# Attention stage of a two-layer megakernel: half-array score matmuls paired across heads, half-width weighted sums, staging spread between reductions, and one merged stage behind attention

## The chip, the cores and the metric

The kernel runs on one core of a Trainium2 chip. The metric is the device time of one execution in microseconds. Engines are called TensorE (PE), VectorE (DVE), ScalarE (ACT), GpSimd (POOL) and SyncE (SP); PEld is the weight load of TensorE. The granted TensorE clock is given as a share of full speed (1.0 is 2.4 GHz, 0.5 is 1.2 GHz).

## What is computed

Two layers on 4096 rows of 256 numbers, each `x = x + s * silu(g)`. The change lies in layer 1: causal attention with 16 heads of 16 and ALiBi, its output projection, and the preparation of the lookup (PEER) that follows it.

```python
q = (x @ Wq + bq).reshape(Bb, Ss, H, HD)          # k, v likewise; H = 16, HD = 16, Ss = 4096
scores = jnp.einsum('bthd,bshd->bhts', q, k) / jnp.sqrt(HD) + alibi[None]
scores = jnp.where(causal[None, None], -jnp.inf, scores)
attn = jax.nn.softmax(scores, axis=-1)
out = jnp.einsum('bhts,bshd->bthd', attn, v).reshape(Bb, Ss, Dd)
s = out @ Wo + bo
...
sim = jnp.einsum('pbnhd,hkpd->pbnhk', xn @ wq.T, keys)   # then top-k, table_down, gelu, table_up
```

## The kernel before

Layer 0 and the projections of layer 1 (`l1_values`) come first and are nearly untouched. `l1_attention` works on pairs of heads, 8 pairs one after the other, in a hardware loop whose body holds two pairs. Keys (`ka`) and queries (`qa`) of a pair lie transposed: head 0 in partitions 0 to 63, head 1 in 64 to 127, each with 16 + 16 + 16 rows for the high and low halves of a 16-bit split and six special rows (bias, and the running maximum that is subtracted). Before the change each head has a `qa` of its own whose other half is zero, so that every score matmul runs over all 128 partitions.

Queries come in 8 blocks of 512 (`b`), each of 4 tiles of 128 (`a`). Per pair there are two kinds of work:

- **Chunks** (288 a pair): scores of one tile of 128 queries against 512 keys go to `sq` (two banks, matmul L1116, with a mask matmul L1119 on the diagonal), and VectorE reduces them to a maximum (L1070). When a block's last chunk is done, `stage_maxima` combines the maxima (L1047 to L1061), TensorE turns them (`turn`, L1159) and ScalarE writes them into `qa`'s special rows (`take_rows`, L1007). Chunks run `AHEAD` (76 chunks, 38 slots) ahead of the slots; those ahead of the first slot are the lead-in.
- **Slots** (144 a pair): scores of 256 keys against 512 queries of one head, transposed, go to `st` (two buffers; matmuls L1131, masks L1135), ScalarE takes the exponential into `pT` (L999), and every second slot four matmuls of 32 columns each, side by side in the array, sum the values weighted by `pT` into `o4` (`weighted`, L1151): a burst. After a block, ScalarE copies `o4` to `o_sb` (L1015), TensorE picks the rows (`pick`, L1167), VectorE divides (`normalise`, L1077 and L1078).

The order on every engine is written out by hand in the functions called `slot`: TensorE and VectorE do two chunks per slot. A matmul into `sq` waits for the reduction two chunks before it (`c_max`), a score matmul for the exponential two slots before it (`c_exp`), a burst for both heads' exponentials.

Behind attention come three blocks, each ended by a barrier: `transpose_rows` turns the result (L193, copies L201), `l1_output` projects it (L1244), adds the bias (L1255) and stores `s1` while ScalarE's queue loads both lookup tables (L1232), and `lookup_weights` loads `wq` and the keys and multiplies them (L1336, copies L1344). `lookup_experts` then runs over 32 tiles, in three overlapping steps per tile; the tables are first read in the third.

## Time and profile before

| | us |
|---|---|
| median of 3 runs (lowest, highest) | 4512.21 (4507.92, 4512.35) |
| profiled execution, its own time | 4514.92 |
| its span | 4513.2 |
| lead-in of attention | 749.6 to 806.0 |
| slots of attention | 806.0 to 2706.7 |
| stage behind attention | 2706.7 to 2798.1 |
| lookup | 2798.1 to 4513.2 |

Busy over the whole span: TensorE 3879.9 us (86%), VectorE 3405.1 (75%), ScalarE 2012.8 (45%), GpSimd 120.9 (3%). Matmuls are pipelined and their ends are modelled, so the distances between starts say more than busy times. In a timeline, a row gives start, length, engine, line, operation, tiles written and read, shape and count, and in brackets the idle time ahead of it with what ended it.

### The profile page before, as it was taken

What the parts mean: (1) busy time and instruction counts of PE and PEld (TensorE: products, weight loads), DVE (VectorE), ACT (ScalarE), POOL (GpSimd) and SP (SyncE); (2) the same over time, 40 slices, a digit from 0 to 9 for tenths busy, and PEclk for the clock granted to TensorE, in tenths of its full rate; (3) what the DMA queues carried; (4) which work ended last, traced back from release to release, by engine and by line L of the source; (5) the groups of instructions that cost most, each with busy time, mean ns of one, the idle gap of its engine ahead of it and who ended that gap; (6) DMA issues with size and microseconds to landing.
All of it is one profiled execution on the core that took longest, in us unless ns stands there. A gap on an engine that the chain in (4) does not pass through costs nothing. (4 is left out here: it accounts for less than half of the span.)

```text
span 4513.2 us, 89939 instructions
## 1 busy us (share of the span) xinstructions
PE 3879.9 (86%) x31231; PEld 2437.4 (54%) x31231; DVE 3405.1 (75%) x11060; ACT 2012.8 (45%) x2321; POOL 120.9 (3%) x142
## 2 busy tenths in 40 slices
PE   5899456999989998999899995589888898888988
PEld 4788342333333333333333334488777787777878
DVE  4122455877778787878787872999999999999995
ACT  2011121576666666666667660233433333333332
POOL 0200220000000000000000000000000000000000
PEclk8799777999999999999999996699989899898889
DMA  2588524001010101010101004000000000000000
GB/s 104 195 293 294 197 90 106 1 1 17 1 18 1 17 1 18 1 17 1 17 1 17 1 1 158 7 12 12 17 12 12 12 12 16 13 12 12 12 13 14
DMA packets 95356, 197.83 MB, mean 44 GB/s; under 512 B 16193, under 2 KB 75881, under 8 KB 81769
## 3 DMA queue, kind: packets, MB, share of 16 engines
q1 hardware_dynamic: 84448, 168.40, 12.1%
q0 software_dynamic: 4608, 12.59, 0.8%
q10 hardware_dynamic: 6048, 13.63, 0.8%
q8 instruction: 141, 2.31, 0.2%
q14 instruction: 111, 0.90, 0.1%
HBM read 154.74 MB, written 39.85 MB: 43 GB/s over the span
## 5 line engine op out<-in xcount | busy, mean ns | idle before, releaser
L1070 DVE TENSOR_REDUCE mxc<-sq 128x1 f32<-128x512 f32 (+2 forms) x2394 | 1441.0, 642 | 396.7 <-PE sq L1116 294.7
L999 ACT ACTIVATE pT<-st,abias_pair 128x1024 f32<-128x1024 f32 (+1 forms) x1159 | 1179.8, 1064 | 588.5 <-PE st L1131 441.4
L1116 PE MATMUL sq<-ka,qa 128*128 128x512 f16 (+2 forms) x2394 | 868.2, 373 | 98.7 <-DVE mxc L1070 33.4
L1116 PEld LDWEIGHTS sq<-ka,qa 128*128 128x128 f16 x2394 | 231.6, 97 | 932.2 <-DVE mxc L1070 814.9
L1131 PE MATMUL st<-qa,ka 128*128 128x512 f16 (+1 forms) x2318 | 680.1, 369 | 23.2 <-issue 22.9
L1151 PE MATMUL o<-pT,vpair 128*32 128x512 f32 (+1 forms) x4624 | 594.7, 584 | 0.0
L1529 PE MATMUL ps_up<-arena,G 128*128 128x256 f32 x2048 | 478.3, 397 | 25.1 <-DVE G L1703 25.1
L1488 PE MATMUL ps_down<-xh_t,arena 128*128 128x128 f32 x4096 | 471.7, 276 | 5.6 <-ACT G L1552 5.6
L1488 PEld LDWEIGHTS ps_down<-xh_t,arena 128*128 128x128 f32 x4096 | 465.6, 192 | 13.1 <-ACT G L1552 11.5
L1529 PEld LDWEIGHTS ps_up<-arena,G 128*128 128x128 f32 x2048 | 406.3, 200 | 87.6 <-DVE G L1703 28.5
L1577 ACT ACT_TABLE_LOAD x32 | 41.1, 1283 | 637.7 <-PE ps_up L1529 637.7
L1131 PEld LDWEIGHTS st<-qa,ka 128*128 128x128 f16 x2318 | 223.7, 101 | 167.5 <-issue 25.4
L1717 DVE TENSOR_TENSOR A<-rowX,iota 128x4096 f16<-128x4096 f16 x128 | 284.5, 2284 | 0.0
L1476 PE MATMUL ps_pick<-B,A 128*128 128x32 f16 x8192 | 239.7, 184 | 42.7 <-DVE G L1703 42.6
L1552 ACT ACTIVATE G<-ps_down 128x512 f32<-128x512 f32 x256 | 150.3, 597 | 243.6 <-PE ps_down L1488 243.2
L1476 PEld LDWEIGHTS ps_pick<-B,A 128*128 128x128 f16 x8192 | 230.2, 101 | 51.1 <-DVE G L1703 49.1
L1703 DVE TENSOR_TENSOR G<-ps_pick,G 128x512 f32<-128x512 f32 x256 | 173.3, 687 | 33.8 <-PE ps_pick L1476 29.2
L612 ACT ACTIVATE h<-ps_h,tab 128x128 f32<-128x128 f32 x160 | 45.8, 368 | 305.9 <-PE ps_h L540 305.9
L1151 PEld LDWEIGHTS o<-pT,vpair 128*32 128x32 f32 x4624 | 91.6, 108 | 142.5 <-ACT pT L999 86.4
L1559 ACT COPY steps<-rise 128x4096 f16<-128x4096 f16 x32 | 115.4, 3605 | 87.8 <-DVE rise L1654 87.8
L540 PEld LDWEIGHTS ps_h<-xe,w 128*128 128x128 f32 x1280 | 151.9, 195 | 4.2 <-DVE xe L578 2.3
L540 PE MATMUL ps_h<-xe,w 128*128 128x128 f32 x1280 | 152.4, 278 | 1.6 <-DVE xe L578 1.6
(250 smaller groups left out, 4290.2 us busy)
## 6 DMA issues: line engine op xcount, KB each, us to landing
w<-in_w SPq DMA_DIRECT2D x80, 1024.0 KB
kq<-halves SPq DMA_DIRECT2D x8, 1024.0 KB, 3.9
ka<-kq SPq DMA_DIRECT2D x54, 128.0 KB
qa<-kq SPq DMA_DIRECT2D x54, 128.0 KB
sorted_x<-blank SPq DMA_DIRECT2D x5, 1024.0 KB, 9.0
xs<-sorted_x SPq DMA_DIRECT2D x40, 128.0 KB
sorted_y<-y ACTq DMA_DIRECT2D x40, 128.0 KB, 1.7
x_rows<-in_x SPq DMA_DIRECT2D x4, 1024.0 KB, 9.8
```

Source lines behind the costliest of these rows:

```text
L540: last = mm(ps_h[b % 2][:, f // 4, (f % 4) * P:(f % 4 + 1) * P], w1[b][:, c, f * P:(f + 1) * P], xe[b % 2][:, c, :], start=(c == 0), stop= ...
L999: nc.scalar.activation(pT[s % 4][:, :, q0:], st[:, s % 2, :, q0:], ACT.Exp, bias=abias[u][:, hd, kt:kt + 1]).then_inc(c_exp.sem, 1)
L1070: nc.vector.tensor_reduce(mxc[:, hd, a, k:k + 1], sq[:, n % 2, 0:w], AXX, ALU.max).then_inc(c_max.sem, 1)
L1116: last = mm(sq[:, n % 2, 0:w], m.qa[uu][hd][:, q:q + P], m.ka[uu][:, k * QB:k * QB + w], start=True, stop=(k < b))
L1131: last = mm(st[:, s % 2, j, q0:], m.ka[u][:, kt * P:(kt + 1) * P], m.qa[u][hd][:, b * QB + q0:(b + 1) * QB], start=True, stop=(r < 0))
L1151: last = mm(o4[r:r + 32, q0:], m.vpair[u][:, GK * g + j, hd, :], pT[(s + hd) % 4][:, j, q0:], start=(g == 0), stop=(g == GK * b + 1))
L1476: last = mm(ps_p[g % 2][:, j, :], A[:, k, :], B[:, half, k, :], start=(half == 0), stop=(half == 1))
L1488: last = mm(ps_h[g % 2][:, j, :], m.down[:, c, g * HB + j, :], xh[:, c, :], start=(c == 0), stop=(c == CC - 1))
L1529: last = mm(ps_o[:, 0:C], G[:, j, :], m.up[:, j, :], start=(j == 0), stop=(j == JJ - 1))
L1552: nc.scalar.activation(G[:, g * HB:(g + 1) * HB, :], ps_h[g % 2][:, :, :], ACT.Gelu).then_inc(c_g.sem, 1)
L1703: v.tensor_tensor(part, ps_p[g % 2][:, :, :].rearrange("p t j -> p j t"), part, ALU.mult).then_inc(c_w.sem, 1)
L1717: last = v.tensor_tensor(A[:, k:k + P // 4, :].rearrange("p t (g r) -> p t g r", r=RL), rowX[:, k:k + P // 4, :].unsqueeze(2).broadcast_to ...
```

## The change

- Both heads share one `qa`; a score matmul, for `sq` and for `st`, reads only the partitions of its head (54 of them, from 0 or from 64). The mask on the diagonal becomes two matmuls over 64 partitions (`from_one`, `below_masked` and so on, built by GpSimd; the memsets of `ka` and `qa` go).
- The chunks of a block are ordered hd 1, 1, 0, 0, and a slot on TensorE is now: scores of the first key tile, one chunk, half a burst (256 of the 512 queries), scores of the second key tile, one chunk. The slot of one head always stands beside chunks of the other. `AHEAD` grows from 76 to 84.
- `stage_maxima` is cut into four steps, each behind one of the next block's first four reductions; two tensor_scalar become one scalar_tensor_tensor; `mxc` and `o_sb` get a second buffer; `turn` comes 5 slots after a block's last chunk instead of 1.
- `pick` runs in two halves at the ends of two slots, its reciprocal and its multiplication are apart from each other.
- `transpose_rows`, `l1_output` and `lookup_weights` become one block: transposes alternate with the projection, all loads are issued at its start, sums have four buffers instead of two. The down table is loaded in attention, the up table when the last transposes are copied; TensorE waits for both ahead of the third step of the lookup.

```diff
-AHEAD = 2 * QT * NQ + 12
+AHEAD = 2 * QT * NQ + 20
...
-    chunks = [(b, hd, a, k) for b in range(NQ) for hd in range(2) for a in range(QT) for k in range(b + 1)]
+    blocks = [[(a, k) for a in range(QT) for k in range(b + 1)] for b in range(NQ)]
+    chunks = [(b, hd, a, k) for b in range(NQ) for x in range(0, len(blocks[b]), 2) for hd in (1, 0)
+              for a, k in blocks[b][x:x + 2]]
...
-    COPY, PICK = 1, 6
+    COPY, PICK, TURN = 1, 4, 5
...
+            act.dma_start(*m.down_load).then_inc(m.tables_in, 16)
             with act.Fori(0, PAIRS // 2) as i:
...
-                    last = mm(sq[:, n % 2, 0:w], m.qa[uu][hd][:, q:q + P], m.ka[uu][:, k * QB:k * QB + w],
+                    used, half = slice(hd * ROWS, hd * ROWS + LO + HD), slice(hd * ROWS, (hd + 1) * ROWS)
+                    last = mm(sq[:, n % 2, 0:w], m.qa[uu][used, q:q + P], m.ka[uu][used, k * QB:k * QB + w],
                               start=True, stop=(k < b))
                     if k == b:
-                        last = mm(sq[:, n % 2, a * P:w], m.identb[:, :], m.after[:, :], start=False, stop=True)
+                        for y in range(2):
+                            last = mm(sq[:, n % 2, a * P:w], m.below_one[half, y, :], m.from_masked[half, y, :],
+                                      start=False, stop=(y == 1))
...
             def slot(i, u, s, began=True):
                 p, uu, n = where(2 * i + u, u, s, SLOTS)
                 x = AHEAD + 2 * s
-                if n % 2 == 0:
-                    maxima_scores(i, u, x, x + 1)
-                scores(p, uu, n)
+                scores(p, uu, n, 0)
+                maxima_scores(i, u, x, x + 1)
+                s0 = n - 3 - (n % 2 == 0)
+                if s0 >= 0:
+                    weighted(p, uu, s0, int(n % 2 == 0))
+                elif began:
+                    weighted(p - 1, 1 - uu, s0 + SLOTS, int(n % 2 == 0))
+                scores(p, uu, n, 1)
...
-                maxima_scores(i, u, x + 1 - n % 2, x + 2)
-                if n % 2 == 1:
-                    if n >= 2:
-                        weighted(p, uu, n - 3)
...
+                maxima_scores(i, u, x + 1, x + 2)
+                for part in range(2):
+                    done = block_before(n, PICK + part)
+                    if done and (began or not done[1]):
+                        pick(p - 1 if done[1] else p, done[0], c_rows.at(p, turns_until(n)), part)
...
+            turn(0)
+            pe.wait_ge(wo_in, 32)
+            for g in range(G):
+                if g + 1 < G:
+                    turn(g + 1)
+                project(g)
+            pe.wait_ge(keys_in, 32)
...
+            act.dma_start(*m.up_load).then_inc(m.tables_in, 16)
```

On TensorE, two slots inside a pair before (the register instruction ahead of a row computes the value that it waits for; `qa_0` and `qa_1` are the two heads' queries):

```order
L1151 MATMUL o<-pT,vpair 32x512 x4
L1114 REGISTER_ALU
L1116 MATMUL sq<-ka,qa_1 128x512
L1127 REGISTER_ALU
L1131 MATMUL st<-qa_0,ka 128x512 x2
L1114 REGISTER_ALU
L1116 MATMUL sq<-ka,qa_1 128x512
L1127 REGISTER_ALU
L1131 MATMUL st<-qa_1,ka 128x512 x2
L1114 REGISTER_ALU
L1116 MATMUL sq<-ka,qa_1 128x512
```

and two slots of the changed kernel, without a tile on the diagonal in the first:

```order
L1157 MATMUL st<-qa,ka 128x512
L1136 REGISTER_ALU
L1139 MATMUL sq<-ka,qa 128x512
L1184 MATMUL o<-pT,vpair 32x256 x4
L1157 MATMUL st<-qa,ka 128x512
L1136 REGISTER_ALU
L1139 MATMUL sq<-ka,qa 128x512
L1154 REGISTER_ALU
L1157 MATMUL st<-qa,ka 128x512
L1162 MATMUL st<-below_masked,from_one 128x128 x2
L1136 REGISTER_ALU
L1139 MATMUL sq<-ka,qa 128x512
```

Between two matmuls into `sq` there stands now one score matmul, or one score matmul and half a burst, instead of two score matmuls, nothing, or a whole burst.

On VectorE, the end of a block of chunks before:

```order
L1070 TENSOR_REDUCE mxc<-sq 128x1
L1046 REGISTER_ALU
L1047 TENSOR_REDUCE mx<-mxc 128x8
L40 REGISTER_ALU
L1049 ISA
L1049 TENSOR_SCALAR mx<-mx,start 128x4
L1049 ISA
L1049 TENSOR_SCALAR mx<-mx,start 128x4
```

and in the changed kernel:

```order
L1083 TENSOR_REDUCE mxc<-sq 128x1
L1055 REGISTER_ALU
L1056 TENSOR_REDUCE mx<-mxc 128x8
L1082 REGISTER_ALU
L1083 TENSOR_REDUCE mxc<-sq 128x1
L40 REGISTER_ALU
L1059 ISA
L1059 SCALAR_TENSOR_TENSOR mx<-mx,start 128x8
L1082 REGISTER_ALU
L1083 TENSOR_REDUCE mxc<-sq 128x1
```

Each staging step now has a reduction of the next block between itself and the step that it depends on.

On TensorE behind attention, where before there were three blocks with a branch at each border:

```order
L193 MATMUL att_ps<-ident,arena 128x128 x64
L186 UNCONDITIONAL_BRANCH
L1235 UNCONDITIONAL_BRANCH
L1244 MATMUL ps_o<-wo,attT 128x256 x64
L1217 UNCONDITIONAL_BRANCH
L1331 UNCONDITIONAL_BRANCH
L1336 MATMUL ps_wk<-keys,wq 128x64 x32
```

the changed kernel has one, of which this is the end:

```order
L1372 MATMUL att_turned<-ident,arena 128x128 x8
L1383 MATMUL ps_o<-wo,attT 128x256 x8
L1372 MATMUL att_turned<-ident,arena 128x128 x8
L1383 MATMUL ps_o<-wo,attT 128x256 x16
L1399 MATMUL att_turned<-keys,wq 128x64 x32
L1347 UNCONDITIONAL_BRANCH
```

The same matmuls stand there, with the transposes of a group ahead of the projection of the group before.

## Rows read from the trace of the kernel before

**Rows 1.** Busy us by stretch (count), clock, DMA share, GB/s: lead-in, then slots.

```profile
core 0: us, PE busy (x) PEld busy (x) DVE busy (x) ACT busy (x) POOL busy (x), PEclk, DMA share, GB/s
749.60:806.00 56.40, 40.10 (x116) 10.31 (x116) 43.90 (x89) 3.46 (x6) 0.00 (x0) 0.50 0.15 21
806.00:2706.70 1900.70, 1787.85 (x11072) 629.28 (x11070) 1491.43 (x2791) 1285.40 (x1355) 9.12 (x14) 0.99 0.05 8
```

**Rows 2.** Costliest groups of the page: busy, mean ns, idle before and its releaser.

```profile
L1070 DVE TENSOR_REDUCE mxc<-sq 128x1 f32<-128x512 f32 (+2 forms) x2394 | 1441.0, 642 | 396.7 <-PE sq L1116 294.7
```

**Rows 3.** Timeline: nine reductions of the lead-in, then two slots inside a pair.

```profile
774.64 5.77 DVE L1070 TENSOR_REDUCE mxc<-sq 128x1 f32<-128x512 f32 x9 [0.28 <-PE sq L1116]
...
1502.31 0.22 PE L1119 MATMUL sq<-after,identb 128*128 128x128 bf16 x1
...
1502.46 1.07 PE L1151 MATMUL o<-pT,vpair 128*32 128x512 f32 x8
...
1503.46 0.39 PE L1116 MATMUL sq<-ka,qa 128*128 128x512 f16 x1
...
1503.68 0.59 PE L1131 MATMUL st<-qa,ka 128*128 128x512 f16 x2
1503.88 2.18 DVE L1070 TENSOR_REDUCE mxc<-sq 128x1 f32<-128x512 f32 x4 [0.61 <-PE sq L1116]
...
1504.39 2.12 ACT L999 ACTIVATE pT<-st,abias_pair 128x1024 f32<-128x1024 f32 x2 [1.08 <-PE st L1131]
...
1505.50 1.06 PE L1151 MATMUL o<-pT,vpair 128*32 128x512 f32 x8
```

**Rows 4.** Timeline of TensorE: a burst of 256 columns and what follows it.

```profile
1281.55 0.64 PE L1151 MATMUL o<-pT,vpair 128*32 128x256 f32 x8
1282.12 0.39 PE L1116 MATMUL sq<-ka,qa 128*128 128x512 f16 x1
```

**Rows 5.** Timeline: what comes once per block (staging, turn, rows, pick, normalise).

```profile
1452.02 0.22 DVE L1047 TENSOR_REDUCE mx<-mxc 128x8 f32<-128x64 f32 x1
...
1453.21 0.62 DVE L1070 TENSOR_REDUCE mxc<-sq 128x1 f32<-128x128 f32 x2
...
1453.34 0.40 PE L1159 MATMUL misc<-ident,stage 128*128 128x128 f16 x4
...
1455.14 1.17 ACT L1007 COPY qa<-misc 6x512 f16<-6x512 f16 x2
...
1282.94 1.03 PE L1167 MATMUL misc<-pick,o_sb 128*128 128x34 f32 x8
1284.01 0.21 DVE L1077 RECIPROCAL rden<-misc 128x8 f32<-128x8 f32 x1 [0.44 <-PE misc L1167]
...
1284.36 0.29 DVE L1078 TENSOR_TENSOR arena<-misc,rden 128x128 f32 x1
```

**Rows 6.** Timeline of ScalarE: copies of the last block of two pairs, no jump between.

```profile
1052.71 0.59 ACT L1015 COPY o_sb<-o 128x512 f32<-128x512 f32 x1 [1.82 <-PE misc L1167]
...
1284.07 0.59 ACT L1015 COPY o_sb<-o 128x512 f32<-128x512 f32 x1 [1.60 <-PE misc L1167]
```

**Rows 7.** Timeline of the stage behind attention (SPq issues loads and stores).

```profile
2707.00 8.85 PE L193 MATMUL att_ps<-ident,arena 128*128 128x128 f32 x64 [2.00 <-PEq L952]
...
2716.73 0.39 SPq L1220 DMA_DIRECT2D wo<-in_wo  x1
...
2720.20 16.61 PE L1244 MATMUL ps_o<-wo,attT 128*128 128x256 f32 x64 [4.35 <-DMA bo<-in_bo]
...
2746.03 2.58 DVE L1255 TENSOR_TENSOR s_sb<-ps_o,bo 128x1024 f32<-128x1024 f32 x2 [14.86 <-DMA s<-s_sb]
...
2764.05 1.23 DVE L1255 TENSOR_TENSOR s_sb<-ps_o,bo 128x1024 f32<-128x1024 f32 x1 [2.23 <-PE ps_o L1244]
...
2782.46 13.92 PE L1336 MATMUL ps_wk<-keys,wq 128*128 128x64 f32 x64 [18.44 <-DMA iota<-in_iota]
...
2798.08 18.38 SPq L1437 DMA_DIRECT2D xs_t<-xgT  x3
```

**Rows 8.** Timeline of TensorE: a full burst at granted clock 0.5.

```profile
1045.74 1.74 PE L1151 MATMUL o<-pT,vpair 128*32 128x512 f32 x8
```

More of the change, by code:

```diff
@@ L885, in l1_attention @@
     pT = [t.sb(f"pT{b}", [P, GK, QB]) for b in range(4)]
[L886 to L887 removed]
+    o_sb = [t.sb(f"o_sb{b}", [P, QB]) for b in range(2)]
+    mxc = [t.sb(f"mxc{b}", [P, 2, QT, NQ]) for b in range(2)]
     mx = t.sb("mx", [P, 2, QT])
@@ L1139, in weighted @@
-            def weighted(p, u, s):
+                used, half = slice(hd * ROWS, hd * ROWS + LO + HD), slice(hd * ROWS, (hd + 1) * ROWS)
+                if j == 0:
+                    if g == 0 and hd == 0:
+                        pe.wait_ge(c_rows.sem, c_rows.at(p, b + 1))
+                    pe.wait_ge(c_exp.sem, c_exp.at(p, s - 1))
+                kt = GK * g + j
+                r = kt - QT * b
+                last = mm(st[:, s % 2, j, q0:], m.ka[u][used, kt * P:(kt + 1) * P],
+                          m.qa[u][used, b * QB + q0:(b + 1) * QB], start=True, stop=(r < 0))
@@ L1141, in weighted @@
+                if r >= 0:
+                    w = (r + 1) * P - q0
+                    for y in range(2):
+                        last = mm(st[:, s % 2, j, q0:q0 + w], m.from_one[half, y, :], m.below_masked[half, y, QB - w:],
+                                  start=False, stop=(y == 1))
+                if j == GK - 1:
+                    last.then_inc(c_st.sem, 1)
+            def weighted(p, u, s, part):
                 b, g, _ = slots[s]
                 q0 = QB // 2 if g == GK * b + 1 else 0
-                pe.wait_ge(c_exp.sem, c_exp.at(p, s + 2))
+                split = g < GK * b + 1
+                if part and not split:
+                    return
+                lo, hi = (part * QB // 2, (part + 1) * QB // 2) if split else (q0, QB)
+                if part == 0:
+                    pe.wait_ge(c_exp.sem, c_exp.at(p, s + 2))
@@ L1421, in stages, with run @@
         return i < NT, 1 <= i <= NT, 2 <= i <= NT + 1, i + 1 < NT, i >= 3
-    def run(eng, step):
-        for i in range(3):
+    def run(eng, step, first=0):
+        for i in range(first, 3):
             step(i, True)
@@ L1532, in _ @@
             sims(0)
-            run(pe, step)
+            for i in range(2):
+                step(i, True)
+            pe.wait_ge(m.tables_in, 32)
+            run(pe, step, 2)
         @block.scalar
```

307 lines of the change are left out of this document (173 added, 134 removed).

## Prediction

> **What bounds the kernel now.** I read the busy times by stretch first, then the costliest groups, then the timeline of single slots. The attention stretch is 1900.7 us of the 4513.2 us span and holds nearly all that the change touches; in it VectorE is busy 1491.4 us (78%) and ScalarE 1285.4 us (68%), at a granted TensorE clock of 0.99 [rows 1]. VectorE's largest group, the reduction of sq, sat idle 396.7 us, of which 294.7 us ended with TensorE's matmul into sq [rows 2]: VectorE is fed by TensorE and often waits for it. TensorE's busy time there (1787.9 us) says less, since its ends are modelled; the starts say what it needs.
>
> Two slots of 3.04 us stand in [rows 3]. The weighted sum (L1151) starts at 1502.46, 0.15 us after a 128-column mask matmul. At 0.22 us per 512 columns (1503.46 to 1503.68) that mask streams 0.05, so 0.10 us is the change to the other array shape. The next matmul into sq starts 1.00 us after the burst did, and VectorE's reduction 0.42 us after that. Nine reductions side by side take 5.77 us: 0.645 us is VectorE's own pace. Per two slots TensorE must start eight matmuls of 512 columns (four for scores, four for maxima) and one burst: 8 x 0.215 + 1.10 = 2.82 us, where VectorE needs 4 x 0.645 = 2.58. With sq in two buffers neither runs ahead. Walking through two slots from a matmul into sq at 0: reductions start at 0.43 and 1.08; the third and fourth matmuls into sq start at 1.29 and 1.78 (the fourth waits for the second reduction, which ends at 1.72, plus 0.06); the burst starts at 2.1 and the next matmul into sq at 3.09. So 1.545 us a slot, by TensorE's order and the wait on sq together; the row has 3.04. A pair of heads is 144 slots, 222.5 us; measured 231.4 us (copies of o_sb at 1052.71 and 1284.07, a pair without the loop's jump) [rows 6]. What comes once per block (turn, pick, staging, minus shorter diagonal chunks) is thus 8.9 us a pair, 1.1 us a block.
>
> **The change part by part.**
> *Half-array scores, paired.* Both heads now share qa, one in partitions 0 to 53, the other in 64 to 117, and each score matmul uses one half. In every slot a score matmul of one head stands beside a maxima matmul of the other (order of the chunks: hd 1, 1, 0, 0; AHEAD and the pairs are multiples of four). If two halves stream together, a couple costs between 0.215 us (wholly together) and 0.43 (one after the other). The trace of before has no half-height matmul. The nearest row is the burst, whose four quarter-width matmuls run side by side (eight of mean 0.6 us in 1.07) [rows 3]; I take 0.24.
> The Trainium skill (TensorE: Matmul & The Clock Gate, Part 3: Packing small matmuls — row/col tiling) says that matmuls on different row groups start some 4 ns apart; no run here shows it yet, and by it a couple would be 0.22 and the slot below 0.01 us shorter.
>
> *Half bursts.* A burst of 256 columns takes 0.57 us to the next matmul (1281.55 to 1282.12) [rows 4], with 0.10 ahead of it 0.67. Two of them are 1.34 where one full burst was 1.10: +0.24 us per two slots, paid for feeding VectorE evenly.
> The row shows a price of some 0.24 us for each burst's change of shape and back. The Trainium skill (TensorEngine Tiling (Array Packing), Tiling Modes, Key Properties) has it that a change of tiling mode drains TensorE, and this speaks against the change: bursts double, and turn and pick, of full height, become such changes among half-height matmuls. By that rule three more changes per block would come, 3 x 0.24 x 64 = 46 us; the trace agrees on the burst and has nothing on half height. The sum goes without it; the upper bound per block below holds it.
>
> *The new slot.* Call B the start of the slot's first matmul into sq. The couple takes 0.24 and the half burst 0.67, so the second couple starts at B + 0.91. Its reduction starts 0.43 later at B + 1.34 and ends at B + 1.98. The next slot's first matmul into sq waits for the reduction of B's chunk, which runs behind that of the chunk before (ended B - T + 1.98) and takes 0.645, plus 0.06: T = 2.69 - T, so T = 1.345 us. TensorE alone needs 0.24 + 0.67 + 0.24 = 1.15, VectorE 1.29. ScalarE's exponential (two take 2.12 us [rows 3]) must end before st comes round two slots later: (1.34 + 1.06 + 0.08) / 2 = 1.24. So VectorE and the wait on sq end last, with 0.055 us of starving. Bounds: 1.29 (burst no cost to VectorE) to 1.40 (a couple of 0.35). The extra mask matmul per diagonal tile hides behind VectorE; where that cover is gone, see the second rival.
>
> *Per block.* Before, staging held VectorE from 1452.02 to 1453.21, turn 0.40 on TensorE, take_rows 1.17 on ScalarE, pick 1.03 on TensorE, normalise 0.21 + 0.29 [rows 5]: 3.6 us with 0.5 for ScalarE's delay, of which 1.1 net showed. After, staging is four single instructions of about 0.2 between reductions (0.8, no waits), pick two halves of 0.6 with 0.2 of slack each (0.8), turn 0.4, normalise 0.5, ScalarE 0.5, less 0.7 for shorter diagonal chunks: 2.3 if all add. But VectorE has less slack to hide them in, so I take 1.9, two thirds more than before's 1.1; bounds 1.1 and 3.0. A pair is 144 x 1.345 + 8 x 1.9 = 208.9 us against 231.4, and 8 pairs give **-180 us**. Ends: 144 x 1.29 + 8.8 = 194.6 gives -294; 144 x 1.40 + 24 = 225.6 gives -46. The jump of the loop stays.
>
> *Lead-in.* AHEAD grows by 8 chunks, 8 x 0.645 = +5.2 us at the start; three blocks there no longer stop for staging and turn (1.2 us of it each, and as much on VectorE): -6. I count nothing. The fewer memsets on GpSimd lie beside TensorE's work and give nothing. The table for the down projection now loads inside attention, one issue on ScalarE's queue and 4.2 MB in a stretch whose DMA share is 0.05 [rows 1]: nothing waits for it there.
>
> *Stage behind attention.* Before it runs from 2707.00 to 2798.08, 91 us: transposes 8.85; then wo is only issued at 2716.73 and TensorE starts 2720.20; projection 16.61 for half of it; then VectorE waits 14.86 us for a store that shares the queues with 8.4 MB of tables; keys 13.92 after 18.44 us of waiting for their loads [rows 7]. Merged: wo lands 3.5 us after the start while the first transposes run; 8 groups of 1.1 (transposes) + 3.46 (the last group's 2.23 + 1.23) to 4.15 (16.61 / 4) for the projection = 36 to 42; keys 13.9, loaded by then; copies and barrier 3: 57 to 63 us. I take **-33 us**; bounds -20 (stores still late) and -40. SP issues the loads for the keys and the constants before the first sum exists, so no store stands behind them. The up table is issued some 40 us into the stage and should land near its end (half of the 8.4 MB that before were in flight from 2720 to about 2766); its first reader is the third step of the lookup, and a step there is 1715 / 32 = 53 us, so the moved wait costs nothing.
>
> Sum: -180 - 33 = -213 against the profiled execution's 4514.9 us, which lies 2.7 us above the median of the runs: **4300 us**.
>
> **Rivals.**
> *VectorE never starves.* Per-block work fits gaps and T is 1.29: -294 - 33, 4185 us. For it: VectorE's whole busy time is 1491 us, so up to 409 us of idling are there [rows 1]. Against: the wait on sq is still two deep.
> *The halves run one after the other.* The change then doesn't do what it says. Each couple costs 0.43, and TensorE alone needs 0.86 + 0.67 = 1.53 us a slot, as much as now; it is then TensorE that ends last, and the doubled masks count: per block 16 for maxima at 0.05 and 8 for scores at 0.08 = 1.5 us, 64 blocks, +98; less 33 for the stage and 30 for staging off the path: +35, **4545 us, slower**. It decides from couples of about 0.40 on. For: a wait on sq stands between the two matmuls of each couple. Against: the burst's matmuls do run side by side.
> *The clock falls.* In the lead-in, where TensorE is fed at VectorE's pace, the granted clock is 0.50 (1.2 GHz) [rows 1], and a full burst then takes 1.74 instead of 1.07 us [rows 8]. Attention after has fewer streamed columns per us. At 0.5 a slot is 2 x 0.43 + 2 x 0.43 + 0.24 = 1.96: +0.32 x 1152 - 33 = +335, 4850 us. Against: in the lead-in TensorE has nothing but one matmul for each reduction to do, while in the slots scores and bursts still stand between, as they did where the clock was 0.99.
>
> **How the numbers follow.** Forecast 0.70, VectorE never starving 0.14, halves in turn 0.11, clock 0.03, no visible change (parts cancel) 0.02. The range takes the forecast's own ends, cut where both bounds would have to fall together, and the first rival: 4185 to 4440; 0.16 and the forecast's tails lie outside. Within 0.2% (9 us) a measurement of this kernel can't tell from no change. Faster 0.83, same 0.04, slower 0.13 (halves in turn mostly, the clock, and a little of the forecast's upper tail).
>
> **What would show it.** Right: matmuls into st and sq of one slot starting within 0.05 us of each other; 1.3 to 1.4 us from burst to burst; VectorE near 88% busy in attention; copies of o_sb some 209 us apart over a pair without the jump; the stage behind near 60 us, with no wait for stores. Wrong: starts 0.2 us apart inside a couple (halves in turn), VectorE idle more than 0.1 us a slot behind TensorE (bursts dearer than 0.67), ScalarE waited for by st (exponentials last), or a granted clock under 0.95 in attention.

## Result

The changed kernel takes 4307.82 us (median of 4 runs, 4298.87 to 4310.02) against 4510.16 us before (4 runs, 4507.92 to 4512.35): a ratio of 0.9543, 95% interval 0.9531 to 0.9554. It is faster by 202 us in the medians; the profiled run, at 4298.87 us the lowest of the four, is 216 us below the profiled run of before.

The busy times by stretch of the changed kernel (us from start to end and length, then PE, PEld, DVE, ACT, POOL busy with counts, granted clock, DMA share, GB/s): ahead of attention, lead-in, slots, stage behind, lookup.

```profile
0.00:743.50 743.50, 531.31 (x2957) 434.67 (x2957) 270.98 (x833) 126.66 (x314) 76.26 (x96) 0.85 0.54 193
743.50:798.60 55.10, 46.09 (x153) 14.84 (x153) 45.28 (x92) 3.47 (x6) 0.00 (x0) 0.50 0.13 20
798.60:2530.40 1731.80, 1658.82 (x16214) 658.24 (x16213) 1442.05 (x2728) 1327.42 (x1355) 9.08 (x14) 0.98 0.07 11
2530.40:2586.40 56.00, 45.73 (x256) 41.07 (x256) 16.55 (x20) 6.76 (x11) 0.00 (x0) 0.88 0.67 234
2586.40:4297.20 1710.80, 1453.46 (x16832) 1304.78 (x16832) 1580.73 (x7329) 592.64 (x638) 17.36 (x32) 0.89 0.04 13
```

Against the stretches of before [rows 1, 7]: slots 1900.7 to 1731.8, **-168.9**; stage behind 91.4 to 56.0, **-35.4**; lead-in -1.3; ahead of attention 749.6 to 743.5, -6.1; lookup 1715.1 to 1710.8, -4.3. The sum is -216.0, the difference of the spans.

The group that answers to [rows 2], from the costliest groups of the page:

```profile
L1083 DVE TENSOR_REDUCE mxc<-sq 128x1 f32<-128x512 f32 (+2 forms) x2402 | 1457.3, 641 | 314.5 <-PE sq L1139 169.8
```

The reduction is as long as before (641 ns); its idle time behind TensorE's matmul fell from 294.7 to 169.8 us. VectorE was not made faster, it is fed earlier. That line names one matmul only. The same group in the slots of attention alone, before and then changed, shows the mask matmul on the diagonal (L1119, now L1143) too:

```profile
L1070 DVE TENSOR_REDUCE mxc<-sq 128x1 f32<-128x512 f32 (+3 forms) x2322 | 1400.0, 644 | 361.3 <-PE sq L1116 285.7 <-PE sq L1119 37.2 <-issue 19.3
L1083 DVE TENSOR_REDUCE mxc<-sq 128x1 f32<-128x512 f32 (+3 forms) x2324 | 1412.5, 642 | 281.6 <-PE sq L1139 164.2 <-PE sq L1143 82.3 <-issue 8.2
```

Behind the matmul itself VectorE idles 121.5 us less; behind the mask, which is two matmuls now, 45.1 us more.

The timeline of two slots inside a pair (start, length, engine, line, operation; TensorE, VectorE and ScalarE, without weight loads) answers to [rows 3]:

```profile
1158.17 0.64 PE L1184 MATMUL o<-pT,vpair 128*32 128x256 f32 x8
...
1159.20 2.48 DVE L1083 TENSOR_REDUCE mxc<-sq 128x1 f32<-128x512 f32 x4 [0.21 <-PE sq L1139]
1159.24 2.23 ACT L1006 ACTIVATE pT<-st,abias_pair 128x1024 f32<-128x1024 f32 x2 [0.46 <-PE st L1157]
1159.37 0.64 PE L1184 MATMUL o<-pT,vpair 128*32 128x256 f32 x8
1159.94 0.39 PE L1157 MATMUL st<-qa,ka 54*128 54x512 f16 x1
1159.95 0.39 PE L1139 MATMUL sq<-ka,qa 54*128 54x512 f16 x1
1160.41 0.39 PE L1157 MATMUL st<-qa,ka 54*128 54x512 f16 x1
1160.55 0.39 PE L1139 MATMUL sq<-ka,qa 54*128 54x512 f16 x1
1160.86 0.64 PE L1184 MATMUL o<-pT,vpair 128*32 128x256 f32 x8
1161.43 0.39 PE L1157 MATMUL st<-qa,ka 54*128 54x512 f16 x1
1161.44 0.39 PE L1139 MATMUL sq<-ka,qa 54*128 54x512 f16 x1
...
1161.94 1.11 ACT L1006 ACTIVATE pT<-st,abias_pair 128x1024 f32<-128x1024 f32 x1 [0.46 <-PE st L1157]
```

Three things are to be seen. A couple starts within 0.01 us (1159.94 and 1159.95, 1161.43 and 1161.44), unless the matmul into sq waits for a reduction (1160.41 and 1160.55). From a half burst to the score matmul behind it it is 0.57 us (1159.37 to 1159.94). And two slots take 2.70 us, from one pair of exponentials (1159.24) to the next (1161.94), where they took 3.04. Over all of attention the most frequent time from an exponential to the second one behind it is 2.69 us, and 3.14 before, so the two slots of [rows 3] are among the quicker ones of that kernel.

ScalarE's timeline has the copies of o_sb that answer to [rows 6]; the first two lie one pair apart, the third lies behind a jump of the loop (all of them, those of [rows 6] too, are copies of a pair's first block, six exponentials into it, not of its last):

```profile
1025.25 0.58 ACT L1022 COPY o_sb<-o 128x512 f32<-128x512 f32 x1
...
1234.96 0.58 ACT L1022 COPY o_sb<-o 128x512 f32<-128x512 f32 x1
...
1454.75 0.58 ACT L1022 COPY o_sb<-o 128x512 f32<-128x512 f32 x1
```

A pair takes 209.7 us inside the loop's body (231.4 before) and 219.8 across the jump. The timeline around that jump:

```profile
1234.64 0.38 PE L1157 MATMUL st<-qa,ka 54*128 54x512 f16 x1
...
1244.21 0.60 PE L1157 MATMUL st<-qa,ka 54*128 54x512 f16 x1 [9.09 <-issue]
...
1244.86 1.08 PE L1184 MATMUL o<-pT,vpair 128*32 128x256 f32 x8
```

TensorE stands for 9 us, and the half burst behind the stop takes 1.08 us instead of 0.64: it runs at the lower clock.

Of the stage behind attention the timeline shows wo issued at the start, one wait for the loads, the projection in groups of 16 matmuls, and the keys, which answer to [rows 7]:

```profile
2531.71 0.39 SPq L1350 DMA_DIRECT2D wo<-in_wo  x1
...
2536.38 1.97 PE L1372 MATMUL att_turned<-ident,arena 128*128 128x128 f32 x8 [2.68 <-DMA bo<-in_bo]
...
2544.36 3.62 PE L1383 MATMUL ps_o<-wo,attT 128*128 128x256 f32 x16
...
2572.92 7.25 PE L1399 MATMUL att_turned<-keys,wq 128*128 128x64 f32 x64
```

No sum waits for a store any more, and the keys take 7.25 us where they took 13.92: TensorE comes to them without the 18.44 us of waiting, and the granted clock of the stage is 0.88 instead of 0.70.

### The profile page after: what moved, and what is told of

Read it like the earlier page. It is cut to its first block and busy times, and to the rows that moved or that the text cites. A ratio compares the mean times of both kernels' runs of the same rounds, so it can differ in the third digit from the quotient of the medians.

```text
span 4297.2 us, 100170 instructions
## 1 busy us (share of the span) xinstructions
PE 3735.4 (87%) x36411; PEld 2453.6 (57%) x36411; DVE 3355.6 (78%) x10999; ACT 2056.9 (48%) x2322; POOL 102.7 (2%) x142
## 5 line engine op out<-in xcount | busy, mean ns | idle before, releaser
L1083 DVE TENSOR_REDUCE mxc<-sq 128x1 f32<-128x512 f32 (+2 forms) x2402 | 1457.3, 641 | 314.5 <-PE sq L1139 169.8
L1006 ACT ACTIVATE pT<-st,abias_pair 128x1024 f32<-128x1024 f32 (+1 forms) x1159 | 1228.5, 1067 | 396.5 <-PE st L1157 249.8
L1139 PE MATMUL sq<-ka,qa 54*128 54x512 f16 (+2 forms) x2402 | 862.5, 377 | 47.4 <-DMA qa<-in_qspec 25.2
L1157 PE MATMUL st<-qa,ka 54*128 54x512 f16 (+1 forms) x2318 | 797.3, 375 | 55.3 <-issue 24.1
L1184 PE MATMUL o<-pT,vpair 128*32 128x256 f32 x8728 | 703.5, 394 | 2.2
L1157 PEld LDWEIGHTS st<-qa,ka 54*128 54x128 f16 x2318 | 203.3, 93 | 625.5 <-issue 479.9
L1139 PEld LDWEIGHTS sq<-ka,qa 54*128 54x128 f16 x2402 | 218.2, 93 | 182.5 <-DVE mxc L1083 124.0
L1184 PEld LDWEIGHTS o<-pT,vpair 128*32 128x32 f32 x8728 | 173.2, 108 | 239.1 <-issue 223.5
L1162 PE MATMUL st<-below_masked,from_one 64*128 64x128 bf16 (+1 forms) x1040 | 157.6, 247 | 0.0
L1143 PE MATMUL sq<-from_masked,below_one 64*128 64x128 bf16 x1094 | 152.9, 222 | 0.0
```

The lines of the kernel that those rows point to most:

```text
L1006: nc.scalar.activation(pT[s % 4][:, :, q0:], st[:, s % 2, :, q0:], ACT.Exp, bias=abias[u][:, hd, kt:kt + 1]).then_inc(c_exp.sem, 1)
L1083: nc.vector.tensor_reduce(mxc[b % 2][:, hd, a, k:k + 1], sq[:, n % 2, 0:w], AXX, ALU.max).then_inc(c_max.sem, 1)
L1139: last = mm(sq[:, n % 2, 0:w], m.qa[uu][used, q:q + P], m.ka[uu][used, k * QB:k * QB + w], start=True, stop=(k < b))
L1143: last = mm(sq[:, n % 2, a * P:w], m.below_one[half, y, :], m.from_masked[half, y, :], start=False, stop=(y == 1))
L1157: last = mm(st[:, s % 2, j, q0:], m.ka[u][used, kt * P:(kt + 1) * P], m.qa[u][used, b * QB + q0:(b + 1) * QB], start=True, stop=(r < 0))
L1162: last = mm(st[:, s % 2, j, q0:q0 + w], m.from_one[half, y, :], m.below_masked[half, y, QB - w:], start=False, stop=(y == 1))
```

## Experiments

All are the changed kernel with the edit shown. "Stretch" is the time from ScalarE's first to its last exponential in the profiled run, which holds only attention's slots; it does not move with the few us by which the stretch ahead differs between runs (in these twelve kernels, whose code ahead of attention is the same, the lead-in starts between 742.9 and 752.4 us).

| run | median us | ratio to before, 95% interval | stretch us | pair without a jump us |
|---|---|---|---|---|
| before | 4510 | 1 | 1894.2 | 231.4 |
| changed kernel | 4307.82 | 0.9543 (0.9531 to 0.9554) | 1724.9 | 209.7 |
| e1 chunks in the same half | 4458.20 | 0.9883 (0.9866 to 0.9899) | 1881.1 | 225.1 to 235.8 |
| e2 whole bursts | 4499.12 | 0.9976 (0.9964 to 0.9987) | 1917.4 | 233.0 to 237.0 |
| e3 staging in one | 4404.81 | 0.9768 (0.9752 to 0.9784) | 1803.9 | 216.2 to 227.3 |
| e4 pick in one | 4302.46 | 0.9536 (0.9521 to 0.9552) | 1722.5 | 209.3 |
| e5 table behind | 4310.18 | 0.9560 (0.9540 to 0.9580) | 1724.1 | 209.3 |
| e6 half reductions | 4259.63 | 0.9443 (0.9426 to 0.9460) | 1685.2 | 204.5 |
| e7 four pairs a body | 4291.72 | 0.9509 (0.9493 to 0.9525) | 1701.0 | 209.3 to 209.7 |
| e8 no loop | 4250.74 | 0.9426 (0.9406 to 0.9446) | 1674.8 | 208.0 |
| e9 burst last | 4275.40 | 0.9474 (0.9458 to 0.9490) | 1698.0 | 206.1 |
| e10 burst last, half reductions | 4186.97 | 0.9283 (0.9268 to 0.9299) | 1613.4 | 195.6 to 196.0 |
| e11 burst last, no loop | 4233.21 | 0.9385 (0.9369 to 0.9400) | 1657.6 | 206.0 |
| e12 turn earlier | 4299.31 | 0.9536 (0.9520 to 0.9551) | 1721.7 | 209.1 |

### e1: does the gain come from the halves streaming together?

```diff
-              for x in range(0, len(blocks[b]), 2) for hd in (1, 0)
+              for x in range(0, len(blocks[b]), 2) for hd in (0, 1)
```

> Within each pair of chunks the order of the heads is turned round (head 0 first), so that the score matmul of a slot stands beside a chunk of the same head, in the same half of the array; nothing else is changed. Theory (the two halves stream together, and that is most of the gain): a couple of matmuls into st and sq now runs one after the other, 0.43 us instead of 0.24; starts inside a couple lie about 0.2 us apart; TensorE needs 0.86 + 0.67 = 1.53 us a slot and ends last; two slots take about 3.06 us instead of 2.69, a pair without the jump some 236 us instead of 209.7, and the whole some 8 x 27 = 210 us more than the changed kernel: about 4510. Rival (the gain comes from the order of the work, the half bursts and the spread staging, the halves run in turn anyway): two slots stay at 2.69, the whole within 10 us of 4308.

Measured: +150 us in the median, +156 in the stretch, three quarters of what the theory said; the rival is out by far. Two slots in the timeline of TensorE:

```profile
1153.15 0.64 PE L1184 MATMUL o<-pT,vpair 128*32 128x256 f32 x8
...
1153.72 0.39 PE L1157 MATMUL st<-qa,ka 54*128 54x512 f16 x2
1153.95 0.62 PE L1139 MATMUL sq<-ka,qa 54*128 54x512 f16 x2
...
1154.50 0.64 PE L1184 MATMUL o<-pT,vpair 128*32 128x256 f32 x8
1155.08 0.39 PE L1157 MATMUL st<-qa,ka 54*128 54x512 f16 x1
1155.30 0.38 PE L1139 MATMUL sq<-ka,qa 54*128 54x512 f16 x1
...
1156.03 0.64 PE L1184 MATMUL o<-pT,vpair 128*32 128x256 f32 x8
```

In the same half a matmul into sq starts 0.22 us behind its score matmul (1155.08 to 1155.30); over the slots of attention the median distance from a score matmul to a matmul into sq that starts next behind it is 0.226 us here and 0.055 in the changed kernel. Two slots are 2.88 us (1153.15 to 1156.03). That it is not 3.06 has its reason in the first two rows: two score matmuls, of this slot and of the next one, start together at 1153.72 (in the other half each), although a matmul into sq stands between them in the program. So half of the pairing comes back across the border of the slots. Part of the 156 us is clock: its mean over the stretch is 0.96 instead of 0.98. The pair least touched by that took 225.1 us, 15.4 more than in the changed kernel, 123 us over eight pairs.

### e2: are the half bursts needed?

```diff
...
-                s0 = n - 3 - (n % 2 == 0)
-                if s0 >= 0:
-                    weighted(p, uu, s0, int(n % 2 == 0))
-                elif began:
-                    weighted(p - 1, 1 - uu, s0 + SLOTS, int(n % 2 == 0))
+                s0 = n - 3
+                if n % 2 == 1 and s0 >= 0:
+                    weighted(p, uu, s0)
+                elif n % 2 == 1 and began:
+                    weighted(p - 1, 1 - uu, s0 + SLOTS)
```

> The weighted sum goes back to one burst of 512 columns in every second slot; all else is as in the changed kernel. Theory (a whole burst keeps TensorE from the sq matmuls longer than two buffers last, so VectorE starves, and that is what the half bursts are for): the two slots take 0.24 + 1.10 + 0.24 + 0.24 + 0.24 = 2.06 us on TensorE, but between the sq matmul ahead of the burst and the one behind it lie 0.24 + 1.10 us, VectorE falls idle for some 0.4 us behind each, and two slots take about 3.1 us instead of 2.69: 576 x 0.4 = 230 us more, about 4540, nothing left of the pairing. Rival (each burst's change of shape, 0.24 us, is what counts, and VectorE is limited by its own 4 x 0.645 = 2.58): two slots take 2.6 us, 576 x 0.09 = 50 us less, about 4255.

(`weighted` then sums all 512 columns in one call.) Measured: +191 us in the median, the theory's direction and most of its 230. Its timeline (TensorE, VectorE, ScalarE):

```profile
1163.51 2.12 ACT L1006 ACTIVATE pT<-st,abias_pair 128x1024 f32<-128x1024 f32 x2 [1.08 <-PE st L1157]
...
1164.29 0.39 PE L1139 MATMUL sq<-ka,qa 54*128 54x512 f16 x1 [0.39 <-DVE mxc L1083]
...
1165.29 1.07 PE L1180 MATMUL o<-pT,vpair 128*32 128x512 f32 x8
1166.29 0.39 PE L1157 MATMUL st<-qa,ka 54*128 54x512 f16 x1
1166.29 0.60 PE L1139 MATMUL sq<-ka,qa 54*128 54x512 f16 x2
...
1166.71 2.12 ACT L1006 ACTIVATE pT<-st,abias_pair 128x1024 f32<-128x1024 f32 x2 [1.08 <-PE st L1157]
1166.74 1.89 DVE L1083 TENSOR_REDUCE mxc<-sq 128x1 f32<-128x512 f32 x3 [0.63 <-PE sq L1139]
```

VectorE stands 0.63 us behind the burst, and TensorE then 0.39 us behind VectorE, since sq is two deep: each waits for the other once in two slots, and these take 3.20 us (1163.51 to 1166.71). With whole bursts the slots take longer than before the change (a stretch of 1917.4 us against 1894.2; part of that is clock, 0.97 in the mean against 0.99); what is left of the gain is the stage behind. Neither part is worth much without the other: e1 gives back 156 and e2 192 of the 169 us that attention had gained.

### e3 and e12: staging in one piece

```diff
-                    since = n - chunks_end[b - 1] if b else n
-                    if since < 4 and (b or x >= CHUNKS):
-                        stage_maxima(pp if b else pp - 1, (b - 1) % NQ, since)
+                    if n + 1 == chunks_end[b]:
+                        for step in range(4):
+                            stage_maxima(pp, b, step)
...
-    COPY, PICK, TURN = 1, 4, 5
+    COPY, PICK, TURN = 1, 4, 4
```

> The four staging steps stand directly behind a block's last reduction again, each waiting for the one before it, and the transposes of the maxima come 4 slots after the block's last chunk instead of 5 (with 5 VectorE would wait for transposes that stand behind its own next reductions). Theory: VectorE loses the waits between the steps, 1.2 us on its queue instead of 0.8, and as sq is only two deep TensorE cannot make up for it: +0.4 to +1.2 us a block, 64 blocks, 25 to 75 us more than the changed kernel: 4333 to 4383. Rival (VectorE has 17% of idle time in attention, the steps fit into it): within 10 us of 4308.

> Only the second edit of the run with staging in one piece: the transposes of the maxima come 4 slots after a block's last chunk instead of 5, staging stays spread. Theory (that edit is harmless and the 97 us of that run were the staging in one piece): within 10 us of 4308. Rival (the earlier transposes meet a pick or stop TensorE for the staging): part of the 97 us, 4330 or above.

e12 has only the last edit and is within its bound (4299.31). So the 97 us of e3 (79 in the stretch) belong to the staging: the direction is the theory's, the size is above its upper end of 75. The stretch of e3 from the view of busy times by stretch:

```profile
806.00:2616.90 1810.90, 1701.34 (x16213) 668.96 (x16211) 1464.77 (x2726) 1331.27 (x1355) 9.09 (x14) 0.95 0.06 11
```

The clock is 0.95, so about a tenth of the stretch ran at the lower level, against 0.98 in the changed kernel. In a pair in which it did not fall, between the copies of the third block at 1304.68 and 1519.26, it took 214.6 us, where the changed kernel takes 209.4 between the same copies: 5.1 us, 0.6 a block, which over eight pairs is 41 us and inside what was expected. The other 38 lie in pairs in which the clock fell; why it fell there, these runs do not tell.

### e4: pick in one piece

```diff
-                for part in range(2):
-                    done = block_before(n, PICK + part)
-                    if done and (began or not done[1]):
-                        pick(p - 1 if done[1] else p, done[0], c_rows.at(p, turns_until(n)), part)
+                done = block_before(n, PICK + 1)
+                if done and (began or not done[1]):
+                    for part in range(2):
+                        pick(p - 1 if done[1] else p, done[0], c_rows.at(p, turns_until(n)), part)
```

> Both halves of the pick stand at the end of one slot again (four matmuls of full height more in that slot, none in the slot before). Theory: TensorE has 0.2 us of slack a slot, so each half hides 0.2 of its 0.6 us; in one piece it hides 0.2 once: +0.2 us a block, 64 blocks, about +13 us, at most +26 if VectorE also starves behind it: 4321 to 4334. Rival (the pieces are covered either way, or the second change of shape costs as much as is gained): within 10 us of 4308.

Measured: 4302.46 us, a pair 209.3 us instead of 209.7. The rival holds: cutting the pick in two is worth nothing.

### e5: the table behind attention again

```diff
-            act.dma_start(*m.down_load).then_inc(m.tables_in, 16)
             with act.Fori(0, PAIRS // 2) as i:
...
+            act.dma_start(*m.down_load).then_inc(m.tables_in, 16)
             for g in range(G):
                 copy_turned(act, nc.scalar.copy, g, 1)
```

> The table for the down projection (4.2 MB) is loaded at the start of the stage behind attention instead of inside attention; all else is as in the changed kernel. Theory (the stage of before was long because tables shared the queues with its loads and stores): the table takes some 18 us of the 16 engines at the 234 GB/s that the stage moves now, wo and the keys land later by part of it, and the stage grows from 56 us to 66 to 74: 4318 to 4326. Rival (the gain of the stage came from having one block and loads issued at its start; who else is on the queues does not matter as long as nobody waits for a store): the stage stays at 56 us, the whole within 10 us of 4308.

In the timeline the first transposes wait for the loads:

```profile
2546.57 1.97 PE L1371 MATMUL att_turned<-ident,arena 128*128 128x128 f32 x8 [13.80 <-DMA bo<-in_bo]
```

13.80 us instead of 2.68. From the first transpose to the first matmul of the lookup it is 67.6 us, against 57.3 in the changed kernel (54.7 to 56.8 in the eleven other experiments): +10.3 or a little more, at the lower end of the theory. The medians differ by 2 us only (runs of 4308.91 to 4320.43 and of 4298.87 to 4310.02); the profile shows the 10 in their place. The table was issued by ScalarE and bo by SyncE. The Trainium skill (DMA: Bandwidth & Descriptors, Issuing engines are not separate DMA queues) says that transfers run on the same 16 engines whichever engine issues them; the trace agrees, by those 11 us.

### e6, e9 and e10: what ends last in a slot?

The prediction's recurrence has VectorE and the wait on sq last, at 1.345 us a slot. e6 makes VectorE cheaper (it leaves half of the scores away from the diagonal out of the maxima):

```diff
                     w = (a + 1) * P if k == b else QB
+                    lo = 0 if k == b else QB // 2
...
-                    nc.vector.tensor_reduce(mxc[b % 2][:, hd, a, k:k + 1], sq[:, n % 2, 0:w], AXX,
+                    nc.vector.tensor_reduce(mxc[b % 2][:, hd, a, k:k + 1], sq[:, n % 2, lo:w], AXX,
...
-    start = (slope[:, None] * (_np.arange(NQ) * QB) / MSCALE).astype(f32)[again]
+    start = (slope[:, None] * (_np.arange(NQ) * QB) / MSCALE - 60.0 / MSCALE).astype(f32)[again]
```

> A reduction away from the diagonal reads only the last 256 of a chunk's 512 columns, so half of these scores are left out of the maxima; for that the constant that is subtracted is raised by 60. The matmuls are unchanged. VectorE's 0.645 us a chunk becomes about 0.4. Theory (VectorE and the wait on sq end last in a slot, ScalarE is next): a slot falls from 1.345 us to 1.24 (ScalarE's exponential and its round trip through st), a pair from 209.7 us to about 195, the whole by 8 x 15 = 120 us to about 4190; if TensorE were next, to 1.15 a slot and about 4100. Rival (TensorE's own order is what ends last already): a slot stays above 1.32 and the whole within 30 us of 4308.

Measured: -48 us in the median, a pair 204.5 us where the theory has 195. Two slots of its timeline (one line was added, so lines are numbered one higher):

```profile
1152.06 2.14 ACT L1006 ACTIVATE pT<-st,abias_pair 128x1024 f32<-128x1024 f32 x2 [0.50 <-PE st L1158]
...
1153.22 0.39 PE L1158 MATMUL st<-qa,ka 54*128 54x512 f16 x1 [0.17 <-ACT pT L1006]
...
1153.62 0.64 PE L1185 MATMUL o<-pT,vpair 128*32 128x256 f32 x8
1153.73 0.42 DVE L1084 TENSOR_REDUCE mxc<-sq 128x1 f32<-128x256 f32 x1 [0.19 <-PE sq L1140]
1154.19 0.39 PE L1158 MATMUL st<-qa,ka 54*128 54x512 f16 x1
...
1154.70 2.26 ACT L1006 ACTIVATE pT<-st,abias_pair 128x1024 f32<-128x1024 f32 x2 [0.50 <-PE st L1158]
```

With VectorE at 0.42 us a chunk two slots still take 2.64 us, only 0.06 less. The rows show a chain that does not touch VectorE: exponential, then the first score matmul into the buffer that came free (1153.22), the half burst behind it (1153.62), the second score matmul (1154.19), the next exponential (1154.70). In the changed kernel, in the rows shown under the result, the same chain is 1159.24, 1160.41, 1160.86, 1161.43, 1161.94: with an exponential of 1.11, its steps are 0.06, 0.45, 0.57 and 0.51, together 2.70. But there the 0.45 has a wait for VectorE in it: the matmul into sq at 1160.55 can start only behind the second of the four reductions from 1159.20, which ends at 1160.49, and in e6 the same step is 0.40. So in the rows of the changed kernel VectorE and the wait on sq still end last, by 0.06 us in two slots, and the chain through st, 2.64 by itself, stands right behind them. The next two runs take the half burst out of that chain:

```diff
                 maxima_scores(i, u, x, x + 1)
-                s0 = n - 3 - (n % 2 == 0)
-                if s0 >= 0:
-                    weighted(p, uu, s0, int(n % 2 == 0))
-                elif began:
-                    weighted(p - 1, 1 - uu, s0 + SLOTS, int(n % 2 == 0))
                 scores(p, uu, n, 1)
...
                 maxima_scores(i, u, x + 1, x + 2)
+                s0 = n - 3 - (n % 2 == 0)
+                if s0 >= 0:
+                    weighted(p, uu, s0, int(n % 2 == 0))
+                elif began:
+                    weighted(p - 1, 1 - uu, s0 + SLOTS, int(n % 2 == 0))
```

> In a slot on TensorE the half burst stands behind the second couple instead of between the two couples; nothing else is changed. Theory (the round trip through a buffer of st ends last: in the changed kernel the exponentials start 1.10 and 1.59 us apart by turns, which is exponential 1.11, to the score matmul 0.06, to the half burst 0.45, to the second score matmul 0.57, to the next exponential 0.51, together 2.70 us for two slots): the round trip loses the half burst and is some 2.0 to 2.2 us; then VectorE with sq two deep ends last, which is fed less evenly now: couples 0.24 apart and then 0.88 to the next slot give (0.06 + 0.88 + 1.075 + 0.645) / 2 = 1.33 us a slot. Two slots take 2.66 us instead of 2.70, 576 x 0.04 = 23 us less, about 4285; down to 4240 where VectorE is never late (2.58). Rival (VectorE ends last now and the even feeding by the half burst between the couples is what keeps it busy): two slots take 2.8 us or more, 4365 or above.

> As the run before, and the reductions away from the diagonal read only 256 of 512 columns (half of these scores are left out of the maxima; the constant that is subtracted is raised by 60), as in the run with half reductions, which took 4260. Theory (there the round trip through st held the slot at 2.64 us for two): with the half burst out of the round trip and VectorE at 0.41 us a chunk, only TensorE's own 1.15 us a slot and ScalarE's 1.06 to 1.11 are left: two slots 2.3 us, 576 x 0.34 = 195 us less than 4260, about 4065. Rival (something else held that run): within 30 us of 4260.

e9: -32 us in the median, -27 in the stretch, where 23 were expected; the rival (2.8 us or more for two slots) is out. With VectorE cheap as well (e10) the same move gives 73 us more than e6 has. That shows the chain through st as a second limit next to VectorE's: taking VectorE's time away alone gives 40 us of stretch, moving the burst alone 27, both together 112. It does not show that the chain was the one that ended last before the move. The 27 fit VectorE and sq just as well: e9's theory has them last behind the move, at 2.66 for two slots, and among the two-slot times of e9 below 3 us 2.67 is the most frequent, where the changed kernel has 2.69. The size in e10 was wrong, 73 instead of 195, and the waits of attention (engine, what it waits for: us in total, times, longest) show why. First e9, then e10:

```profile
ACT pT L1006 <- PE o L1184: 381.5, 473, 3.1
PEld st L1157 <- ACT pT L1006: 279.5, 616, 1.6
PEld sq L1139 <- DVE mxc L1083: 214.3, 633, 1.1
```

```profile
DVE mxc L1084 <- PE sq L1140: 466.4, 973, 2.3
PEld st L1158 <- ACT pT L1006: 404.3, 780, 1.9
ACT pT L1006 <- PE o L1185: 299.6, 473, 3.1
```

An exponential now waits for the burst that empties its buffer of pT (four of them): the burst has left the chain through st and stands in one through pT. I had left that wait out. VectorE in e10 has 466 us of waiting and is not what ends last.

### e7, e8 and e11: the jump of the loop

e7 puts four pairs into the loop's body, e8 writes all eight out; e8's edit on TensorE:

```diff
-            with pe.Fori(0, PAIRS // 2) as i:
-                for u in range(2):
-                    for s in range(LEAD, LEAD + SLOTS):
-                        slot(i, u, s)
+            for p in range(PAIRS):
+                for s in range(LEAD, LEAD + SLOTS):
+                    slot(p // 2, p % 2, s)
```

The same is done on VectorE and ScalarE; in e7 the loop stays and its body has four pairs.

> The hardware loop of attention has four pairs of heads in its body instead of two, on TensorE, VectorE and ScalarE: one jump is left of three. Theory (a jump costs what a pair across it takes more than a pair inside: 10.1, 12.4 and 14.1 us; the engines stand still and TensorE comes back at the lower clock): the first and the third go, 24 us less, about 4284. Rival (the longer body has to be fetched as it runs and costs as much elsewhere): within 10 us of 4308.

> The eight pairs stand one behind another without a loop on TensorE, VectorE and ScalarE; waits compare with constants where the loop had registers. Theory: all three jumps go, 10.1 + 12.4 + 14.1 = 37 us less, about 4271; the register instructions that go too were hidden and give nothing. Rival (the register instructions ahead of each wait stood in the way of issuing): a slot falls below 1.33 us too, and the whole below 4255. Second rival (code that runs once is slower to come than code that runs again): the gain is missing, within 10 us of 4308 or above.

e7: the stretch is 23.9 us shorter, as expected (24); the median shows 16, and in the profiled run the lookup, which is not touched, takes 14 us more than in the changed kernel's (1722.6 and 1708.1 from its first matmul). e8: the stretch of e8 from the view of busy times by stretch:

```profile
809.60:2484.40 1674.80, 1637.77 (x16191) 645.68 (x16190) 1431.55 (x2713) 1328.34 (x1353) 9.09 (x14) 1.00 0.07 11
```

50 us shorter, the mean clock 1.00, and every pair takes 208.0 us. The three jumps (37) and 1.7 us for each of eight pairs (13) make up the 50. That the pair itself got shorter is for the first rival, if less than it said; which of the removed register instructions did it was not tried.

> The half burst behind the second couple (4275 alone) and the eight pairs without a loop (4251 alone) together. Theory (two separate costs, the round trip through st in every slot and the three jumps): the gains add, 33 + 57 = 90 us under 4308, about 4218. Rival (without the loop the waits against constants had already shortened the same round trip, so part of one gain is in the other): 4230 to 4250.

4233.21 us, the fastest kernel that computes everything, 74.6 us below the changed one. The theory's 4218 is missed; the rival (4230 to 4250) holds. A pair takes 206.0 us without the loop and 206.1 with it, so the 1.7 us a pair that e8 saved are not there a second time once the burst stands last.

## Why the prediction was right, and where it was not

- **Couple, 0.24 us.** Right: starts 0.01 us apart, and in the other order of heads 0.22 (e1). The Trainium skill (TensorE: Matmul & The Clock Gate, Part 3: Packing small matmuls — row/col tiling) has some 4 ns; the rows, at 0.01 us, agree.
- **Half burst, +0.24 us per two slots, paid for even feeding.** Right: 0.57 to the next matmul, and e2 shows what whole bursts cost.
- **Sum, -213.** The profiled run is 216 us faster, but 10 of these come from code that the change does not touch, and this is luck; lead-in, slots and stage give -205.6, the medians -202.
- **Slot, 1.345 us.** Right (2.70 for two in the rows, 2.69 most often), and VectorE with the wait on sq is what mostly ends last: in 686 of 1148 slots the first matmul into sq starts as a reduction lets it go (some 0.06 us behind its end), in 490 the score matmul beside it starts as an exponential does, and in 311 of these both. The bursts come 1.20 and 1.49 us apart by turns (1158.17, 1159.37, 1160.86), as the recurrence T = 2.69 - T allows, which fixes only the sum of two slots.
- **ScalarE's way through st.** This term was mis-sized: "(1.34 + 1.06 + 0.08) / 2 = 1.24". Summed as there, from the exponential's end to the next one's start, it had 0.08 + 0.91 + 0.43 = 1.42 us; e6, where VectorE does not hold it up, has 0.05 + 0.40 + 0.57 + 0.51 = 1.53, and an exponential alone is 1.11, not 1.06. So it is 1.32, not 0.105 us a slot behind VectorE but 0.025, and e6 gained 48 us where 120 were expected from the 1.24.
- **VectorE's own pace, 0.645 us.** This was misread. The nine reductions of [rows 3] are not side by side: they start 0.59 to 0.83 us apart and wait for sq in between. Four side by side take 2.48 us (1159.20), three 1.89 (e2), so one more costs some 0.60. VectorE alone needs 1.20 us a slot, not 1.29, and starves 0.14 us a slot, not 0.055; the recurrence hardly moves, as it follows two reductions to the end of the second (1.29 by the rows). The first rival by this pace would be some 4080 us, not 4185; either way it did not come, and with a reduction of 0.42 us the slot is still 1.32 (e6).
- **Signs of being wrong.** Two of the four came, though the forecast held. VectorE idled more than 0.1 us a slot behind TensorE: (164.2 + 82.3) / 1152 = 0.21, by the shorter pace, by the masks, and by what comes once per block; the bursts are not dearer than 0.67. And score matmuls waited for ScalarE, in the 490 slots above.
- **Masks on the diagonal.** They were to hide behind VectorE. They do not wholly: VectorE idles 82.3 us behind them, 37.2 before. What that costs in time no run separates; it lies in the per-block figure.
- **Per block, 1.9 us.** The number is right, (209.7 - 144 x 1.35) / 8 = 1.9, by a choice between 1.1 and 3.0 whose parts did not all hold. Spreading the staging is worth 0.6 a block (e3), cutting the pick nothing (e4); the prediction had counted both. The 1.1 of before is too high, since its slots are mostly 1.57 and not 1.545 us: (231.4 - 72 x 3.14) / 8 = 0.7. What the changes of shape around turn and pick cost (the 46 us in the prediction) no run separates.
- **Attention -180.** -168.9: a pair fell by 21.7 us instead of 22.5, which is 6 us over eight, and the jumps, which were to stay as they were, add 3 (10.1, 12.4 and 14.1 us where before they were 11.3, 12.3 and 10). The lower clock behind a jump lasts 10.2, 17.1 and 20.5 us now, 6.8, 10.2 and 6.8 before; in the 11.3 and 12.3 some 1.5 us each belong to the border of two pairs in the body, where the clock before fell for 3.4 us and now does not. VectorE is 83% busy (1442.05 of 1731.80), not 88: the staging's instructions take 47.6 us where they took 67.5, but most of the 49 us less is that single instructions overlap with their neighbours (VectorE's groups add up to 1491 us, and to 1499 before).
- **Lead-in.** Nothing counted, -1.3 measured.
- **Stage behind, -33.** -35.4. Projection and transposes take 4.33 us a group (2544.36 to 2548.69), 35 for eight, just under the 36 to 42; the keys 7.25, not 13.9, since the clock there is no longer at its lower level; in return TensorE waits 2.68 us for the loads. The table inside attention is worth 10 us of the 35 (e5); that the rest comes from merging the blocks and issuing the loads early is read from the rows, no run takes it back. The tables of before had landed by 2745, not 2766 (the second was issued at 2720.55 and took 24.4 us); the up table now lands at 2581.9, ahead of the stage's end, as forecast.
- **Clock.** The third rival did not come: 0.98 in attention, and the lower level only in the 10 to 20 us behind each jump.
- **Not predicted.** -6 ahead of attention and -4 in the lookup need no effect of the change: between kernels that are alike there the first varies by 9.5 us, and the lookup, from its first matmul, lies between 1707 and 1723.
- **Halves in turn.** The second rival decides from 0.40 us for a couple; e1, where they do run in turn within a slot, comes to 4458 and not to 4545, because couples form across the border of slots.

## What to carry to other kernels

When two engines feed each other through two buffers, pairing work and cutting the long piece that stands between are one change: measured apart, each looked worth nearly everything or nearly nothing, depending on which was left. Walk every ring of buffers through the schedule (here sq, st and pT) with the distances between starts before naming the one that ends last, and take a wait for another engine out of a chain before comparing it; sq and st lay 0.025 us a slot apart (1.345 and 1.32), and pT took over as soon as both were relieved (e10). An engine's pace is read from rows in which it waits for nothing. A long loop body should be tried without the loop: three jumps cost 37 of 1725 us here, in the stop and in the lower clock behind it.

## What was not expected of the hardware

- A matmul in one half of the array starts ahead of one in the other half that stands before it in the program: in e1 two score matmuls start at 1153.72 and the matmul into sq between them at 1153.95.
- At the loop's three jumps TensorE stands 9.1, 7.2 and 7.9 us, and behind the first it runs a half burst in 1.08 us instead of 0.64. Without a loop the same instructions come with no such stop, although none of them runs twice.
- The mean granted clock in attention was 0.95 to 0.97 in e1, e2 and e3, against 0.98 in the changed kernel and 1.00 without jumps. In the first three it also fell inside pairs, away from the jumps; the runs do not tell why.
